# A fourth set of score stacks, K/Q copies in 2 KB lines, and the V bias carried through the output weight

## The diff under test

A fourth pair of stacks `kst3` and `qst3` is laid over the place of `fi_hi` and `fi_lo`. Items 0 to 11 use four sets, the later ones three. The weight chunks change order: the second FFN weight comes at places 82.5 to 97.5, the first FFN weight behind it at 107 to 125, after item 11's scores. The columns of the Q and K weights are permuted so that a source partition holds two neighbouring heads of one half: a copy now reads 64 partitions with 2 x 256 floats each. The mask rows get a program of their own, the Q stack is sent in two halves at two places, the row of maxima goes in one DMA instead of two, and queries and the layernorm ahead of them move about one place earlier. The bias of V is no longer added by VectorE; ScalarE copies V in one instruction, and once for each layer TensorE multiplies the bias by the output weight (4 fp32 matmuls), VectorE adds the result to the row of the output bias. (The softmax weights of a row sum to one, so this is the same quantity.)

```diff
 NSET = 3
+VSET = 3
-        kst, qst = stacks[0::2], stacks[1::2]
+        _, kst3, qst3 = overlay([("fill_s", [P, 18432]), ("kst3", KS, F32R), ("qst3", KS, F32R)])
+        kst, qst = stacks[0::2] + [kst3], stacks[1::2] + [qst3]
+        SET = [n % 4 for n in range(12)] + [0, 1, 2, 0] + [n % 3 for n in range(NA, 3 * B)]
...
+        BIAS_AT = (3.1, STEP * 5 + 2.9, T_C0 - 9.3)
+        R_OUT = (R_CO, R_SO, R_SV + R_LO)
...
-        T_CHUNK = [6 + 9 * i for i in range(8)] + [STEP * B + 30 + 9 * i for i in range(4)] + [T_E0 + 5 + 3 * i for i in range(4)]
+        T_CHUNK = [6 + 9 * i for i in range(4)] + [STEP * B + 18.5 + 5 * i for i in range(4)] + [STEP * B + 43 + 6 * i for i in range(4)] + [T_E0 + 5 + 3 * i for i in range(4)]
...
-                def stack(n, which):
-                    j = n % NSET
+                def stack(n, which, halves=(0, 1)):
+                    j = SET[n]
                     dst = qst[j] if which == "q" else kst[j]
-                    for s in range(2):
+                    for s in halves:
                         for c in range(3):
-                            sp.dma_start(dst[64 * s + DH * c:64 * s + DH * (c + 1), :, :].bitcast(F32), PARTS[which][c][:, s, :].bitcast(F32)).then_inc(sm[f"stk_{which}{j}"], 16)
+                            sp.dma_start(dst[64 * s + DH * c:64 * s + DH * (c + 1), :, :].bitcast(F32), PARTS[which][c][64 * s:64 * s + 64, :, :].bitcast(F32)).then_inc(sm[f"stk_{which}{j}"], 16)
...
                 def stack_k(n):
-                    j = n % NSET
+                    j = SET[n]
                     yield kv_start(n) - 6.7 if n else -9
-                    if n >= NA + NSET or NSET <= n < NA:
-                        sp.wait_ge(sm["st_ps"], HG * (n - NSET + 1))
+                    if n >= NA + NSET or 4 <= n < NA:
+                        sp.wait_ge(sm["st_ps"], HG * (last_user(n) + 1))
...
+                def stack_mask(n):
+                    j = SET[n]
+                    yield start_of(n) - 8.5 if n > 1 else -5 - n
...
                 def stack_q(n):
-                    j, t0 = n % NSET, start_of(n)
-                    yield t0 - 6.8
+                    j, t0 = SET[n], start_of(n)
+                    yield t0 - (8.3 if n and n - (last_user(n) or -9) > 3 else 6.8)
...
-                    stack(n, "q")
+                    stack(n, "q", (0,))
+                    yield t0 - 6.8
+                    stack(n, "q", (1,))
                     yield t0 + (8.1 if lead(n) else 8.9)
                     sp.wait_ge(sm["m_row"], n + 1)
-                    for s in range(2):
-                        r = 64 * s + max_row(n)
-                        sp.dma_start(qst[j][r:r + 1, :, :].bitcast(F32), m_hi[HG * s:HG * (s + 1), :].bitcast(F32)).then_inc(sm[f"stk_m{j}"], 16)
+                    r = max_row(n)
+                    sp.dma_start(qst[j][r:r + 65:64, :, :].bitcast(F32), m_hi[:].bitcast(F32)).then_inc(sm[f"stk_m{j}"], 16)
...
                 def queries(n):
                     t0 = start_of(n)
-                    yield t0 - 13.4
+                    yield t0 - (14.6 if n not in (0, NA) else 13.4)
...
+                def out_bias(a):
+                    yield BIAS_AT[a]
...
+                    for i in range(2 * KD):
+                        k, half_w = i // 2, W[a][3][i % 2]
+                        last = pe.matmul(bias_bank(a), cols[:, 6 + a, k:k + 1].to_broadcast([P, P]), half_w[:, k, :].bitcast(F32),
+                                         start=(i == 0), stop=(i == 2 * KD - 1))
+                    last.then_inc(sm["bo_ps"], 1)
...
+                def values(n):
+                    yield kv_start(n) - (4.15 if n not in (NA, NA + 1) else 4.35)
+                    j = n % VSET
+                    act.wait_ge(sm["v_ps"], n + 1)
...
+                    act.activation(vext[j][:, :, :, 0:DH], G[1].rearrange("p (t h d) -> p t h d", t=TB, d=DH), ACT.Copy).then_inc(sm["v_ready"], 1)
...
-                def values(n):
-                    yield kv_start(n) - 4.35
...
-                    for t in range(TB):
-                        last = dve.tensor_tensor(vext[j][:, t, :, 0:DH], G[1][:, t * D:(t + 1) * D].rearrange("p (h d) -> p h d", d=DH),
-                                                 rows[:, R_SV if layer(n) else R_CV, :].rearrange("p (h d) -> p h d", d=DH), ALU.add)
-                    last.then_inc(sm["v_ready"], 1)
+                def out_bias(a):
+
+                    yield BIAS_AT[a] + 1.2
+                    dve.wait_ge(sm["bo_ps"], a + 1)
+                    dve.wait_ge(sm[("rowsA_ld", "small_ld", "rowsC_ld")[a]], (16, 80, 16)[a])
+                    row = rows[:, R_OUT[a], :]
+                    dve.tensor_tensor(row, bias_bank(a), row, ALU.add).then_inc(sm["bo_s"], 1)
...
     def head_cols(w):
 
-        return w.reshape(-1, 2, HG, DH).transpose(0, 1, 3, 2).reshape(w.shape)
+        return w.reshape(-1, 2, HG // 2, 2, DH).transpose(0, 3, 1, 4, 2).reshape(w.shape)
```

More of the change, by code:

```diff
@@ L78, in side_by_side, with build @@
             pass
-def build(nc, x, ctxT, mask, wA, colA, rowA, fi, fo, fib, rw, rb, ein, eout, wC, colC, rowC, w1, w2, b1, out):
+def build(nc, x, ctxT, mask, wA, colA, rowA, fi, fo, fib, rw, rb, ein, eout, wC, colC, rowC, colV, w1, w2, b1, out):
     moe_in = nc.dram_tensor("moe_in", [NE * CAP, D], F32, kind="Internal").ap()
@@ L106, in build @@
         half = sb("half", [P, 2])
-        vext = [sb(f"vext{j}", [P, TB, H, 2 * DH]) for j in range(NSET)]
+        vext = [sb(f"vext{j}", [P, TB, H, 2 * DH]) for j in range(VSET)]
         probs = [sb(f"prob{r}", [P, 2, TB, S]) for r in range(4)]
@@ L220, in xb, with users, last_user @@
             return xres[:, TB * (n % B):TB * (n % B) + TB, :]
+        SET = [n % 4 for n in range(12)] + [0, 1, 2, 0] + [n % 3 for n in range(NA, 3 * B)]
+        def users(n):
+            return [i for i in range(n + 1) if SET[i] == SET[n]]
         def used(n):
-            return n // NSET + 1
+            return len(users(n))
+        def last_user(n):
+            return users(n)[-2] if used(n) > 1 else None
         ITEMS = range(3 * B)
@@ L471, in _ @@
                 side_by_side(setup(), weights(), *(context(n) for n in ITEMS if layer(n) != SELF),
-                             *(stack_k(n) for n in ITEMS), *(stack_q(n) for n in ITEMS),
+                             *(stack_mask(n) for n in range(B + 4)), *(stack_k(n) for n in ITEMS), *(stack_q(n) for n in ITEMS),
                              *(expert_weights(e) for e in range(NE)), *(expert_tokens(e) for e in range(NE)), *(expert_store(e) for e in range(NE)),
@@ L505, in queries @@
                     pe_project_T(pe, G[0], W[layer(n)][0], (hT_hi, hT_lo)).then_inc(sm["q_ps"], 1)
+                def out_bias(a):
+                    yield BIAS_AT[a]
+                    if a == 0:
+                        pe.wait_ge(sm["w0_lo"], 4)
+                        pe.wait_ge(sm["cols_s"], 48)
+                        pe.wait_ge(sm["k_split"], 1)
+                    elif a == 1:
+                        pe.wait_ge(sm["w_lo_s"], 4)
+                        pe.wait_ge(sm["res_s"], 3)
+                    else:
+                        pe.wait_ge(sm["w_lo_s"], NCHUNK)
+                        pe.wait_ge(sm["y_ready"], NE - 1)
+                    for i in range(2 * KD):
[3 more added lines that the diff above has]
+                    last.then_inc(sm["bo_ps"], 1)
                 def keys_values(n):
@@ L612, in pv @@
                             p, s = 2 * u + i // 2, i % 2
-                            last = pe.matmul(half_bank[32 * i:32 * i + 32, :], vext[n % NSET][:, t, s * HG + p, :],
+                            last = pe.matmul(half_bank[32 * i:32 * i + 32, :], vext[n % VSET][:, t, s * HG + p, :],
                                              probs[p % 4][:, s, t, :], start=(t == 0), stop=(t == TB - 1),
@@ L784, in mod @@
                     last.then_inc(sm["upd_ps"], 1)
-                side_by_side(*(queries(n) for n in ITEMS), *(keys_values(n) for n in ITEMS), *(attention(n) for n in ITEMS),
+                side_by_side(*(queries(n) for n in ITEMS), *(keys_values(n) for n in ITEMS), *(out_bias(a) for a in range(3)), *(attention(n) for n in ITEMS),
                              *(ffn(f) for f in range(B)), *(route(g) for g in range(len(GROUPS))), *(expert(e) for e in range(NE)),
@@ L820, in high @@
                     if n:
-                        act.wait_ge(sm[f"stk_{which}{(n - 1) % NSET}"], 96 * used(n - 1))
+                        act.wait_ge(sm[f"stk_{which}{SET[n - 1]}"], 96 * used(n - 1))
                     for m in range(KD):
@@ L943, in mod @@
                         act.activation(mg[:, i % 2, m, :], T_PS[:, m * P:(m + 1) * P], ACT.Gelu_apprx_tanh, bias=b1c[:, m:m + 1]).then_inc(sm["mgelu"], 1)
-                side_by_side(setup(), mask_rows(), *(queries(n) for n in ITEMS), *(high(n, "k", kv_start(n) - 8.1 if n else -14.5) for n in ITEMS), *(attention(n) for n in ITEMS),
```

(17 more changed lines are left out.)

107 lines of the change are left out of this document (54 added, 53 removed).

## The program it belongs to

```python
x = x + L0_xattn(layernorm(x), ctx, mask, ...)   # cross attention, self attention, FFN of width 1024
x = x + L0_ffn(layernorm(x), ...)                # router, top 2 of 8, 7 experts of capacity 256
x = x + L1_xattn(layernorm(x), ctx, ctx, ...)    # a second cross attention
x = x + L1_ffn(layernorm(x), ...)                # per batch, the best 128 of 256 tokens through an FFN

def _mha(x, ctx, mask, qw, qb, kw, kb, vw, vb):
    q, k, v = heads(x @ qw + qb), heads(ctx @ kw + kb), heads(ctx @ vw + vb)
    scores = einsum('bhqd,bhkd->bhqk', q, k) / sqrt(16)
    if mask is not None: scores = scores + mask
    return einsum('bhqk,bhkd->bqhd', softmax(scores), v).reshape(...)
# followed by  h @ ow + ob  and the residual (and a layernorm in L0)
```

## Baseline

| | before |
|---|---|
| median of 3 runs | 943.43 us (942.08 to 1312.43) |
| the profiled execution | 937.4 us, span 935.7 us |
| PE busy | 775.4 us, 83% |
| DVE busy | 556.4 us, 59% |
| ACT busy | 424.9 us, 45% |
| POOL busy | 410.9 us, 44% |
| DMA packets | 77115, of which 72397 under 2 KB |
| granted TensorE clock, mean | 0.923 of full speed |
| chain that ended last | PE 54%, DVE 12%, DMA 11%, SP issue 8%, POOL 6% |
| K and Q stack copies (L395) | 288 copies, 128 KB each; median 6.3 us (K) and 4.6 us (Q) to landing |

### Profiler output for the unedited kernel

One profiled execution on the slowest core, in us unless ns is written; L12 is line 12 of the kernel. 1 busy time (PEld: TensorE's weight loads), 2 busy tenths in 40 slices (PEclk: granted clock), 3 DMA queues, 4 the chain that ended last, 5 costly groups with the idle time before them and its releaser, 6 DMA issues.

```text
span 935.7 us, 16978 instructions
## 1 busy us (share of the span) xinstructions
PE 775.4 (83%) x6612; PEld 632.8 (68%) x6612; DVE 556.4 (59%) x1164; ACT 424.9 (45%) x708; POOL 410.9 (44%) x421
## 2 busy tenths in 40 slices
PE   4578999999999879999762699992467999779897
PEld 4456767777777548999762588881355767548896
DVE  5557988887888744556746011202577998755432
ACT  3145666666676666556420111220124667564232
POOL 8634574542365345544686311005865356124200
PEclk9779999999999999999965799996559999999999
DMA  8985798857885502300250462361577985500011
GB/s 191 167 126 84 120 125 117 124 85 110 106 122 77 75 1 91 113 2 1 70 177 12 148 206 87 57 146 57 109 111 96 126 103 72 70 2 2 23 34 34
DMA packets 77115, 83.72 MB, mean 89 GB/s; under 512 B 8910, under 2 KB 72397, under 8 KB 76992
## 3 DMA queue, kind: packets, MB, share of 16 engines
q1 hardware_dynamic: 73786, 76.44, 45.7%
q0 software_dynamic: 3072, 6.04, 2.6%
q10 hardware_dynamic: 178, 0.16, 0.0%
HBM read 36.70 MB, written 10.11 MB: 50 GB/s over the span
## 4 chain that ended last, share of the span: by engine, by line
PE 54%; DVE 12%; DMA 11%; SPq 8%; POOL 6%; issue 5%; ACT 3%; POOLq 0%; DVEq 0%; ACTq 0%
SPq L395 7%; PE ps L186 7%; PE ps L187 6%; PE ps L188 6%; DVE nmax L1256 6%; PE ps L714 6%; PE ps L551 5%; PE ps L728 5%; DMA kst<-mask_dram 4%; DMA kst<-k_parts 4%; PE ps L767 3%; PE ps L613 3%; PE ps L573 3%; PE ps L777 3%; PE ps L210 2%
## 5 line engine op out<-in xcount | busy, mean ns | idle before, releaser
L1256 DVE TENSOR_REDUCE nmax<-ps 128x4 f32<-128x1024 f32 x192 | 234.7, 1224 | 86.6 <-PE ps L551 84.6
L850 ACT ACTIVATE prob<-ps 128x1024 f32<-128x1024 f32 x192 | 196.2, 1022 | 78.2 <-PE ps L573 75.6
L1023 POOL TENSOR_TENSOR rstd<-var,half 128x2 f32<-128x2 f32 x56 | 41.2, 735 | 276.7 <-DVE var L1196 217.9
L551 PE MATMUL ps<-kst,qst 50*128 50x256 f32 (+1 forms) x768 | 99.5, 340 | 44.9 <-DVE nmax L1256 29.9
L551 PEld LDWEIGHTS ps<-kst,qst 50*128 50x128 f32 (+1 forms) x768 | 60.4, 195 | 90.1 <-DVE nmax L1256 58.8
L613 PE MATMUL ps<-prob,vext 128*32 128x256 f32 x1536 | 104.6, 390 | 0.6 <-ACT oext L863 0.6
L573 PE MATMUL ps<-qst,kst 51*128 51x256 f32 (+1 forms) x768 | 82.3, 293 | 16.0 <-ACT prob L850 9.7
L573 PEld LDWEIGHTS ps<-qst,kst 51*128 51x128 f32 (+1 forms) x768 | 61.3, 192 | 22.7 <-ACT prob L850 13.6
L1116 POOL DMA_INDIRECT gat<-moe_out,slu x32 | 35.5, 1109 | 72.6 <-DMA moe_out<-vext 63.9
L613 PEld LDWEIGHTS ps<-prob,vext 128*32 128x32 f32 x1536 | 40.7, 110 | 31.4 <-issue 3.5
L1027 POOL TENSOR_SCALAR hres<-xres,mv,rstd 128x256 f32<-128x256 f32 x48 | 59.0, 1234 | 2.6
(11 more groups left out here) (218 smaller groups left out, 2075.7 us busy)
## 6 DMA issues: line engine op xcount, KB each, us to landing
kst<-k_parts SPq DMA_DIRECT2D x144, 128.0 KB, 6.3
qst<-q_parts SPq DMA_DIRECT2D x144, 128.0 KB, 4.6
e_in<-in_ein SPq DMA_DIRECT2D x5, 1024.0 KB, 5.3
e_out<-in_eout SPq DMA_DIRECT2D x5, 1024.0 KB, 8.9
ctx_raw<-in_ctxT SPq DMA_DIRECT2D x16, 256.0 KB, 7.3
ew_in<-in_ein SPq DMA_DIRECT2D x2, 1024.0 KB, 5.9
ew_out<-in_eout SPq DMA_DIRECT2D x2, 1024.0 KB, 8.5
out<-xres SPq DMA_DIRECT2D x8, 256.0 KB, 2.1
```

Source lines behind the costliest of these rows:

```text
L551: last = pe.matmul(score_pair(n, p)[:, 512 * s + S * t:512 * s + S * (t + 1)], qst[j][a:b, p, t * P:(t + 1) * P], kst[j][a:b, p, :], start ...
L850: act.activation(probs[p % 4][:].rearrange("p i t s -> p (i t s)"), T_PS, ACT.Exp).then_inc(sm["exp_done"], 1)
L1256: dve.tensor_reduce(nmax[n % 2][:, :, :, p].rearrange("p t s -> p s t"), score_pair(n, p).rearrange("p (s t k) -> p s t k", s=2, t=TB), AX ...
```

## Timing with the edit

Run time went down by 0.95%.

The changed kernel took 934.73 us (median of 9 runs, 929.8 to 939.23); the kernel before, on the same chip in the same rounds, 945.09 us (941.56 upwards). The ratio of the two is 0.9905, 95% interval 0.9875 to 0.9934: about 10 us, 1% faster. One execution of the kernel before took 1312.43 us; it is left out of the ratio.

The account below looks back on a forecast made before the run. The prediction took the attention stages to be bound by TensorE's order of work, with small gaps at item borders. Its terms, -9 - 5 - 3 + 4 = -13 us, took 943.4 to about 930 us, range 919 to 941 us (8 in 10).

Parts of the forecast that it names:

- the term for the third layer: Third attention layer, where VectorE also holds the chain: two additions fewer per item, with the copies, save an estimated 5 us.
- the term for the borders: Item borders of the first two layers: 0.5 to 0.7 us back per item, about 9 us over 14 borders.
- Three ways off the path: K stack copy before the scores: fourth set, mask rows ahead and 64 partitions of 2 KB lines take it off the path.
- 3 us at the first items: First item of each attention stretch: it waits less for its copies, 3 us saved together.
- 4 us for the bias matmuls: 12 new fp32 matmuls and three additions: 4.8 us on the fullest engine at 399 ns a matmul, 4 us counted.
- The counter-case: V copy on ScalarE delays an exponential, 0.6 to 0.8 us in 24 items; with denser weight chunks holding SyncE, about 955 us.

## Afterwards

### Why the prediction was right, and which of its terms were off

The prediction was 930 us, 13 us faster, with a range of 919 to 941 us. The time was 934.7 us, 10 us faster (ratio 0.9905, 0.9875 to 0.9934). Direction and cause were right; the term for the third layer was too large, and the term for the borders came out right on the average of two layers that behaved quite differently.

The main cause of the gain is that the copies into the K and Q stacks, all issued by SyncE one behind the other, no longer decide when an item's scores start in the first two attention layers. At one border of the first layer before, 11.4 us of issue for 17 copies and a landing of 7.0 us ran one after the other; from 105 to 310 us the K stack's landings and the issue of the copies were 45% of the chain that ended last. After the change they are under 6%. Items 2 to 15 came every 18.76 and 18.93 us in two traces of the kernel before and every 18.44 us after it (every 18.25 to 18.27 us at most borders), and at item 15 the changed kernel was 4.2 and 9.8 us ahead of the two. Both traces of the kernel before are faster than its median of 945.1 us, so at the end of the third layer they show 4.0 and 8.4 us of the 10.

TensorE's granted clock is not the cause: its mean was 0.914 over the executions of the changed kernel and 0.912 over 35 of the kernel before. By a straight line through those 35 that goes with about 1 us (an estimate).

Neither the fourth set nor the 2 KB lines nor the V part is needed for the gain while the others are there. With three stack sets instead of four, all else as changed, the kernel took 934.4 us; with 1 KB lines in the copies instead of 2 KB 934.5 us; with V and its bias back on VectorE 934.1 us. With sets and lines undone together it took 937.9 us, and items came every 18.87 us; with all three undone, 941.7 us. Without the fourth set all copies of an item wait for the item three earlier; in the kernel with all three undone, issue and landing then took 16.5 us ahead of the scores. That kernel keeps the new order of the copies. From item 2 to 8 it is still 2.0 and 5.5 us faster than the two traces of before, but from item 8 to 15 it is 1.8 and 3.1 us slower. A fourth set in the old order was not run, so whether the order is needed beside it is open. With three sets, the six K copies of an item took 10.1 us from first issue to last landing in 2 KB lines and 10.7 us in 1 KB lines, and that is what the traces show of how the longer lines let three sets suffice. Masks ahead of K and one copy for the maxima, alone in the kernel before, gave 940.3 us, and 2 KB lines alone there 938.4 us; in which stage these two gained isn't shown, as their traces at item 15 lie between the two of the kernel before. The earlier query projection alone gave 947.9 us, no gain.

Point by point:

- **The border gives back 0.5 to 0.7 us per item, about 9 us in all, not the 7 us of the landing.** Right on the average, and in part by luck. Items 2 to 15 took 243.9 and 246.2 us in the two traces of before and 239.7 us after it, of which 1.8 us are bias matmuls that the other did not have: 6.0 and 8.2 us over 13 borders, 0.46 and 0.63 us each. But the 18.62 us from which the prediction worked were the distance of two borders of the second layer, where seven borders gave back only 0.1 to 1.3 us together. The first layer, whose borders it had not read, had items 18.3 to 20.9 us apart, and six borders gave back 4.6 and 8.2 us. The copies that landed last there were mostly the masks', not K's (20.0% against 7.4% of the chain from 105 to 310 us). The reasoning, that TensorE's own work fills about 18 us of each item, is borne out by the floor at 18.25 to 18.27 us that the changed kernel shares with those that have a single part undone.
- **Three ways off the path: the fourth set, the masks ahead, the 2 KB lines.** They were added up as if each did part; the fourth set and the lines are alternatives. The median landing of the K copies was 5.5 us in the changed kernel with either line length; with three sets it was 5.8 us in 2 KB lines and 6.3 us in 1 KB lines; in the kernel before 6.3 and 6.4 us, and 6.4 us with 2 KB lines alone there (from a third of the copies). So the line length has a small part in the landing at most, and the larger step, from 6.3 to 5.5 us, came with either line length once the copies were ordered over four sets. The Trainium skill says in "DMA: Bandwidth & Descriptors", section "Why small descriptors are slow (HBM only)", that transfers within SBUF don't suffer the penalty of small descriptors; the medians of this case agree with four sets and differ by 0.5 us with three.
- **5 us in the third layer from VectorE's relief and the copies.** Too large. From item 16 to 23 the changed kernel took 136.3 us, before 137.8 and 139.0 us in the two traces: 1.5 to 2.7 us. VectorE stayed full there (60.28 us busy of 70 before, 61.30 us after), and that layer has three sets in both kernels. With V on VectorE again it took 137.8 us, so the relief of VectorE was worth 1.5 us; nothing is left that the copies can be shown to have given.
- **3 us at the first items.** Of the size of the scatter. From item 0 to item 2 it was 40.9 and 42.8 us in the two traces of before and 40.7 us after, of which 2.0 us are bias matmuls: 2.2 and 4.1 us. But over all kernels tried this stretch took 39.0 to 44.5 us. In the third layer, items 16 to 18 took 41.7 to 41.8 us before and after, so nothing was gained there.
- **4 us for the bias matmuls.** Right in size, though not as counted: only eight of the twelve are on the chain. The four of the first layer take 1.97 us of it and the four of the second 1.73 us (each shows as two instructions in the trace). That is 0.43 to 0.49 us a matmul, against the 0.40 us assumed. The third group, at 660 us, ran in the gap ahead of the third layer while the chain went through the projection, the Q copies and a landing of 6.6 us; it isn't on the chain there.
- **The counter-case, V on ScalarE ahead of an exponential.** It did not come: the exponential's wait for the transposed scores fell from 75.6 to 72.2 us, and undoing V moved the time by 0.6 us.

The measured gain is 10.4 us where 13 us were forecast. The third layer alone was put 2.3 to 3.5 us too high, which is of that size. The stretch between the second and the third layer took 1.5 to 2.8 us more than before, for which the sum had no term; it is not shown that the change caused it.

### What to carry to other kernels

When a transfer is the last wait ahead of a stage, count the issue of all the transfers in front of it in the same queue, not only its landing: here 11.4 us of issue stood ahead of 7 us of landing. But the gain is only the distance to the next limit (0.5 to 0.6 us of 18.9 us an item), so price a hidden landing by what the bound engine has left, not by the landing, and read that distance in every stage: here it was 0.8 to 1.4 us a border in the first layer and at most 0.2 us in the second. Where several repairs of one wait come together, undo them in pairs as well as singly: the fourth set and the longer lines each looked worthless alone, and the two together were worth 3.5 us of the time (the intervals just overlap) and 5.3 us from item 2 to item 15.

### What the runs showed of the hardware

- Executions of one and the same kernel spread by 10 us and more: 938.2 to 950.8 us over 35 runs of the kernel before. TensorE's granted clock goes with it: the nine shortest of them (up to 942.8 us) had a mean clock of 0.910 to 0.921, the nine longest (from 948.2 us) 0.902 to 0.911. In the kernel with all three parts undone, one item of the third layer took 24.99 us where the four behind it took 18.4 to 20.4 us; the stretch around it was granted 0.74 of full speed, with matmuls of the query projection 0.21 us apart, against 0.12 us at full clock (the levels are 2.4 and 1.2 GHz):

```profile
716.00:742.00 26.00, 22.40 (x171) 16.65 (x170) 19.75 (x30) 11.57 (x21) 15.20 (x17) 0.74 0.80 107
742.00:760.00 18.00, 17.87 (x192) 13.16 (x191) 17.33 (x36) 12.40 (x19) 7.51 (x7) 1.00 0.84 104
```

  Single item periods must therefore be read beside the granted clock before a wait is blamed for them.
- Twice the line length and half the packets of a copy within SBUF left its issue as it was (median 607 and 598 ns). It took a little off the work of the DMA engines: the same bytes filled 42.2% of their span in the changed kernel and 45.0% with 1 KB lines (queue, kind, packets, MB, share):

```profile
q1 hardware_dynamic: 55170, 76.47, 42.2%
...
q1 hardware_dynamic: 73602, 76.47, 45.0%
```

  An item's six K copies landed 0.1 to 0.6 us sooner as a group: 10.1 against 10.7 us with three sets, 9.6 against 9.9 us with four, and 10.45 against 10.54 and 10.66 us in the kernel before. Each of these is one trace, and only the first is a clear step.
